# The second propagation of a graph kernel: block products in nine slots each, and chunks of dense blocks alone four slots earlier

### What does this kernel compute?

```python
def _graph_conv(x, W, edge_src, edge_dst, edge_weight, n_nodes):
    support = x @ W
    msg = support[edge_src] * edge_weight[:, None]
    return jax.ops.segment_sum(msg, edge_dst, num_segments=n_nodes)

h = relu(layernorm(x))
x = x + graph_conv(graph_conv(h, W1), W2)        # first and second propagation
h = relu(layernorm(x))
# edge_nn_r(S) = relu(relu(S @ W_rel[r].T + b_rel[r]) @ W_rel[r].T + b_rel[r])
msgs = where(rel == r, edge_nn_r(h[src]), 0)     # two relations
agg = segment_sum(msgs, dst)                     # third propagation
i, f, g, o = split(agg @ W_ih.T + b_ih + b_hh)
hn = sigmoid(o) * tanh(sigmoid(i) * tanh(g))
x = x + mlp(hn)                                  # 256 -> 128 -> 128 -> 256
```

### What was edited?

The first four products of the second propagation take nine slots each instead of ten, so the later ones begin one to four slots sooner. Nine of the ten chunks that rest on blocks alone start four slots sooner (chunk 15 stays in slot 65, which is behind the last quad). The loads of the kept blocks are issued behind other chunks' stores to follow. The work itself is the same.

```diff
--- before.py
+++ after.py
@@ -73,8 +73,8 @@
 Product = namedtuple("Product", "prop first slots place build")
 PRODUCTS = (Product(0, 10, 11, 0, 0), Product(0, 21, 11, 1, 1), Product(0, 32, 11, 0, 2), Product(0, 43, 10, 1, 3),
             Product(0, 53, 10, 0, 4),
-            Product(1, 4, 10, 0, 4), Product(1, 14, 10, 1, 3), Product(1, 24, 10, 0, 2), Product(1, 34, 10, 1, 1),
-            Product(1, 44, 10, 0, 0),
+            Product(1, 4, 9, 0, 4), Product(1, 13, 9, 1, 3), Product(1, 22, 9, 0, 2), Product(1, 31, 9, 1, 1),
+            Product(1, 40, 10, 0, 0),
             Product(2, 6, 15, 1, 5), Product(2, 21, 15, 0, 6), Product(2, 41, 14, 1, 7), Product(2, 55, 14, 0, 8))
 FIRST_SECOND = sum(product.prop == 0 for product in PRODUCTS)
 FIRST_THIRD = sum(product.prop < 2 for product in PRODUCTS)
@@ -94,7 +94,7 @@
 
 STARTS = ({4 * c + 5: c for c in range(15)}, {4 * c + 5: c for c in range(15)}, {4 * c + 9: c for c in range(0, 20, 2)})
 STARTS[0].update({23: 16, 35: 17, 39: 18, 47: 19, 55: 20, 62: 21, 63: 15, 64: 22, 65: 23, 66: 24})
-STARTS[1].update({19: 24, 27: 22, 31: 23, 35: 20, 39: 21, 47: 18, 51: 19, 55: 17, 59: 16, 65: 15})
+STARTS[1].update({15: 24, 23: 22, 27: 23, 31: 20, 35: 21, 43: 18, 47: 19, 51: 17, 55: 16, 65: 15})
 STARTS[2].update({69: 22, 77: 24, 88: 20})
 PAIRS = len(STARTS[2])
 ORDER = tuple(tuple(starts[q] for q in sorted(starts)) for starts in STARTS)
@@ -500,10 +500,10 @@
                     store_messages(n, c)
                     if n in (2, 3):
                         load_part(7, ((0, 2), (2, PIECES))[n - 2])
-                    if n in (6, 7):
-                        load_part(8, ((0, 2), (2, PIECES))[n - 6])
-                    if n in (11, 12):
-                        load_part(9, ((0, 2), (2, PIECES))[n - 11])
+                    if n in (5, 6):
+                        load_part(8, ((0, 2), (2, PIECES))[n - 5])
+                    if n in (9, 10):
+                        load_part(9, ((0, 2), (2, PIECES))[n - 9])
                 sp.wait_ge(messages_stored, 16 * CHUNKS)
                 load_messages(0)
                 for n, c in enumerate(ORDER[2]):
```

### Where does the old version spend its time?

One profiled execution on the slowest core, in us unless ns is written; L12 is line 12 of the kernel. 1 busy time (PEld: TensorE's weight loads), 2 busy tenths in 40 slices (PEclk: granted clock), 3 DMA queues, 4 the chain that ended last, 5 costly groups with the idle time before them and its releaser, 6 DMA issues.

```text
span 1184.1 us, 17881 instructions
## 1 busy us (share of the span) xinstructions
PE 978.1 (83%) x5722; PEld 725.5 (61%) x5722; DVE 625.9 (53%) x2401; ACT 291.8 (25%) x700; POOL 812.4 (69%) x858
## 2 busy tenths in 40 slices
PE   0578989899994698999999987698888689978766
PEld 0246767677772476777777765476566467756454
DVE  7686758676732233343334355967366656433331
ACT  4220131313111122223334363011311311212212
POOL 3777777777663777776667662777777777777770
PEclk9989989999997799999999999899999889999868
DMA  8536363633334335547363333433333553333431
GB/s 276 163 109 223 109 229 107 227 113 111 103 116 157 105 116 168 178 119 237 104 221 115 112 116 126 149 105 110 112 107 113 170 158 114 112 116 105 123 115 32
DMA packets 74362, 162.86 MB, mean 138 GB/s; under 512 B 15831, under 2 KB 44566, under 8 KB 73751
## 3 DMA queue, kind: packets, MB, share of 16 engines
q0 software_dynamic: 40320, 110.15, 31.4%
q1 hardware_dynamic: 33943, 51.49, 12.7%
HBM read 135.67 MB, written 25.91 MB: 136 GB/s over the span
## 4 chain that ended last, share of the span: by engine, by line
PE 70%; DVE 13%; issue 9%; ACT 5%; DVEq 2%; DMA 1%; SPq 0%; ACTq 0%
PE dense_ps L1552 25%; PE build_ps L1523 10%; PE quad_ps L1325 8%; PE window_ps L1339 7%; DVE sel L784 4%; DVE part L938 3%; PE ps_a L1369 2%; PE ps_a L1354 2%; PE ps_c L1392 2%; PE ps_b L1417 2%; PE ps_c L1403 2%; ACT rel_t L1151 2%; PE ps_a L1417 2%; PE ps_a L1403 2%; PE ps_c L1417 2%
## 5 line engine op out<-in xcount | busy, mean ns | idle before, releaser
L583 POOL DMA_INDIRECT rows<-table_messages,msg_idx x336 | 322.4, 960 | 128.3 <-issue 101.4
L1552 PE MATMUL dense_ps<-part,hid 128*128 128x256 f32 x1400 | 340.7, 389 | 8.0 <-DVE acc L956 4.3
L583 POOL DMA_INDIRECT rows<-table_mid,src_idx x252 | 238.3, 946 | 114.4 <-issue 70.6
L583 POOL DMA_INDIRECT rows<-table_hidden,src_idx x252 | 242.3, 962 | 94.8 <-issue 87.2
L1552 PEld LDWEIGHTS dense_ps<-part,hid 128*128 128x128 f32 x1400 | 268.2, 195 | 62.4 <-issue 22.1
L805 DVE TENSOR_TENSOR acc<-window_ps,acc 128x128 f32 x210 | 60.1, 286 | 343.4 <-PE window_ps L1339 343.4
L1086 ACT ACTIVATE spread_rows<-quad_ps 128x256 f32<-128x256 f32 x210 | 80.1, 382 | 588.8 <-PE quad_ps L1325 573.0
L1325 PE MATMUL quad_ps<-rows,sel 128*32 128x256 f32 x1680 | 142.5, 412 | 96.4 <-issue 72.2
L1523 PE MATMUL build_ps<-keyed,lo_hot 128*128 128x300 f32 x504 | 180.2, 459 | 19.4 <-DVE part L938 15.6
L938 DVE TENSOR_TENSOR part<-build_ps,part 128x300 f32 x252 | 116.9, 464 | 138.4 <-PE build_ps L1523 130.9
L1339 PEld LDWEIGHTS window_ps<-spread,spread_rows 128*128 128x128 f32 x840 | 131.8, 201 | 37.8 <-ACT spread_rows L1086 19.8
(11 more groups left out here) (190 smaller groups left out, 844.5 us busy)
## 6 DMA issues: line engine op xcount, KB each, us to landing
kept_parts<-part SPq DMA_DIRECT2D x3, 3200.0 KB, 11.8
part<-kept_parts SPq DMA_DIRECT2D x15, 640.0 KB, 6.6
hid<-table_messages SPq DMA_DIRECT2D x2, 3072.0 KB
table_messages<-out_rows SPq DMA_DIRECT2D x23, 256.0 KB
rows<-table_messages,msg_idx POOLq DMA_INDIRECT x336
rows<-table_hidden,src_idx POOLq DMA_INDIRECT x252
rows<-table_mid,src_idx POOLq DMA_INDIRECT x252
nodes<-x SPq DMA_DIRECT2D x5, 640.0 KB, 7.2
```

What stands on the lines that cost most here:

```text
L583: pool.indirect_dma_start(rows[:, slot, s, :], None, table[p][:, :], bass.IndirectOffsetOnAxis(ap=index, axis=0))\
L1552: last = nc.tensor.matmul(dense_ps[:, k * WINDOW:(k + 1) * WINDOW], hid[:, c, k * P:(k + 1) * P], parts[own.place][:, c, :], start=(c == 0 ...
```

### What were the times without the change?

| what | us |
|---|---|
| median of 3 runs (1187.85 to 1191.46) | 1189.46 |
| the profiled execution's own time | 1185.95 |
| its span | 1184.1 |
| TensorE busy (83% of the span) | 978.1 |
| GpSimd busy (69%) | 812.4 |
| VectorE busy (53%) | 625.9 |
| ScalarE busy (25%) | 291.8 |
| chain that ended last | TensorE 70%, VectorE 13%, issue 9%, ScalarE 5% |

### What happened to the run time?

New time over old: 0.9968, so close to no change.

The changed kernel takes 1185.24 us (median of 6 runs, 1183.73 to 1187.20) against 1189.12 us of the kernel before on the same chips (6 runs). The ratio is 0.9968 with a 95% interval of 0.9953 to 0.9984, that is 3.9 us less, between 1.9 and 5.6.

A forecast was written before the change was run, and what follows sets the result against it. Gathers were to set the pace early and in the light tail, TensorE between; slot 62 multiplies near 711.5 instead of 712.9 us, another 2 us come behind it: 1189.5 - 3.5 = 1186.0 us, between 1181.0 and 1191.0.

The forecast's parts named there:

- TensorE waits for gathers in the first third and the moved work fills the waits: Second propagation, first third: TensorE waits 8.4 us for gathers; some 6 of 15 us of moved work fall into that.
- Moved work is neutral for TensorE, so what isn't absorbed comes back at the end: Second propagation: no work removed; about 9 us of products and 6 us of a chunk move to before slot 50.
- From there TensorE alone could reach slot 62 in about 43 us: Second propagation, from slot 50, beginning near 664 us: TensorE without the gathers' limit would reach slot 62 in about 43 us.
- The gathers hold it to 47.5: Slots 50 to 62: gathers for slots 54 to 62 wait for buffers, nine times 5.0 us plus some 2.5 us.
- 2 us at the end, behind slot 62: End of second propagation: another 2 us saved, as slot 62 no longer holds an extra chunk's second products.
- The way to a slower kernel, transfers of the kept block holding TensorE up: Kept blocks load two slots apart, holding TensorE up another 4.1 us: kernel near 1193 us; chance of slower 0.13.

### Why the time fell by 3.9 us, and what the prediction had right and wrong

The main cause of the gain is that early waits of TensorE for gathered rows are filled with work that used to come later: in the first 23 of the 63 slots of the second propagation they took up 6.9 us of it. Most of what that brings is lost again, 4.6 us, by eight of the nine chunks that were moved. This is read from the second propagation, from its first multiplication of gathered rows (slot 0) to the first gather of the third.

**The size and direction: right, in part by luck.** 1186.0 us was forecast and 1185.24 measured, from a median of 1189.12 before. The forecast's 3.5 us were to come from the second propagation; in the traces it accounts for 2.0 us, at the edge of the measured interval of 1.9 to 5.6 us. The rest of the difference between the medians isn't located by one profile of each, and it makes the total look closer to the forecast than its parts are. By parts, the work ahead of slot 50 was forecast to make slot 50 9 us later and made it 9.0; the passage from slot 50 to 62 was to be some 10.5 us shorter and was 10.4; what follows was to be 2 us shorter and was 0.5.

**TensorE waits for gathers in the first third and the moved work fills the waits: right.** The waits of 400 to 520 us fell from 8.4 to 1.8 us, where 6 us less was forecast, and slot 50 began at 663.0 us, where 664 was forecast. That these waits are the gain was tested by taking half of the gathers away in both kernels. Then nothing is left to fill: the change makes slots 0 to 50 longer by 15.9 us and not by 9.0, and the second propagation 3.3 us longer instead of 2.0 shorter. (The medians of these two kernels, 1170.77 and 1172.30 us, lie 1.5 us apart, which their intervals don't tell from nothing; the comparison rests on the traces.) What the prediction didn't see is who fills the waits. Chunk 24 alone, started in slot 15 instead of 19, made the second propagation 4.9 us shorter (1183.43 us in all, ratio 0.9954, 0.9937 to 0.9971). It overlaps a wait of 4.13 us, at which a block was being read back from DRAM, and it also saves the slow clock after that wait: the clock granted there was 0.67, and five matmuls took 3.00 us instead of 2.32.

**Moved work is neutral for TensorE, so what isn't absorbed comes back at the end: wrong.** The prediction took about 15 us out of the last slots, 9 for products and 6 for a chunk, and put 15 us ahead of them. Ahead of slot 50 that is about what arrives, 15.9 us with half the gathers. From slot 50 to 62 only 10.9 us leave then, and 1.7 behind. Part of this is a slip in the sum: the removed chunk's last products lie behind slot 62's multiplication, yet the whole 6 us were subtracted from slots 50 to 62 and 2 us more behind them. The rest is that a chunk has two prices. Among products TensorE pays 5.8 us for one more in four slots (25.5 us against 19.7). In the last slots, where the removed chunk had stood, the passage from slot 50 to 62 is only 2.1 us shorter without it: TensorE now waits 1.2 us there for ScalarE's copies and 0.4 us for gathered rows, which it didn't before. With the eight other chunks put back to their old slots and the rest of the change kept, the second propagation took 346.7 us instead of 351.4, and the kernel 1181.73 us (ratio 0.9925, 0.9900 to 0.9949). So these eight moves cost 4.6 us. In the traces the whole is: chunk 24 alone -4.9, the nine-slot products and their loads on top -1.7, the eight chunks +4.6, together -2.0 us.

**"From there TensorE alone could reach slot 62 in about 43 us": wrong, and hidden by a number that fitted. The gathers hold it to 47.5: right, but by a hair.** Slots 50 to 62 took 47.6 us, and GpSimd gathered without a pause for them, so the gathers' limit is where it was forecast. But with half the gathers they still took 47.1, not 43, and the trace shows a single wait of 0.38 us for gathers, at slot 62. What else holds these slots is the chunk work, whose last two stages still fill slots 59 and 60, and ScalarE, whose clears of 1.25 us stand ahead of the copy that TensorE needs next. With the five clears moved behind the pass and the gathers of slots 54 to 62 halved, both at once, the slots took 44.6 us. The gathers' limit is real but almost level with the other one; it would have stopped a gain there and did not cause the loss.

**2 us at the end, behind slot 62: too high, and for a reason that was not foreseen.** From slot 62 to the first gather of the third propagation it is 17.9 us instead of 18.5. With half the gathers it is 16.8 instead of 18.5, so what the removed chunk had there is worth 1.7 us, near the forecast. In the profile of the changed kernel the granted clock fell to 0.66 from 713 to 718 us, two groups of matmuls took 1.76 and 1.92 us instead of 1.13 and 1.06, and so only 0.5 us of the 1.7 came. Why the clock fell there, and whether it does in every execution, stays open.

**The way to a slower kernel, transfers of the kept block holding TensorE up: not here, but close by.** With the products in nine slots and no chunk moved, the block came too late for its product: TensorE waited 3.0 us for it and then ran with a granted clock of 0.50, slot 22 took 12.1 us, and the kernel gained nothing that can be told (ratio 0.9995, 0.9985 to 1.0005). With chunk 24's start moved as well, and nothing else, slot 22 took 4.6 us. The change escapes this because chunk 24's store then comes early in the queue that also issues the load.

### What carries over to other kernels?

Ask where moved work arrives, not only where it leaves: one chunk cost 5.8 us in slots where TensorE was full and gave back under 3 us in slots that the copies of ScalarE also held. Fill the stretch that waits and stop there; here one move of nine shortened the second propagation more than the whole change did, 4.9 against 2.0 us in the traces (the intervals of the two ratios overlap; that of the whole change, 0.9953 to 0.9984, and that of the kernel without the eight other chunk moves, 0.9900 to 0.9949, don't). And where a transfer is issued behind another chunk's store, changing the order of chunks moves the transfer as well, so parts of such a change can't be judged one by one without looking at that queue.

### What did the runs show of the hardware that was not expected?

A wait of 3 to 4 us of TensorE costs more than itself. After 4.13 us of standing still the granted clock was 0.67 over the next 5 us, after a wait of 3.0 us it was 0.50, that is 1.2 GHz throughout, and ten records of product matmuls took 4.64 us instead of 2.32. Filling the first wait removed both costs.

The granted clock also fell without such a wait. Behind slot 62 of the changed kernel it was 0.66 over 5 us, after 3 us in which TensorE was busy for 1.48 and waited at most 1.14 us at a time. With half the gathers TensorE had been busy for 1.91 of 3.5 us there, with a wait of 1.59 us, and the clock stayed at 1.00; with the clears moved and the last gathers halved the same wait of 1.59 us was followed by products of 1.87 and 1.91 us, slow as in the changed kernel. The traces don't show what made the difference.

The gathers of the third propagation, 336 of the same instructions in the same order, took 423.1 to 426.3 us from the first to the last in the profiles of kernels that don't differ there. That spread of 3 us is as large as the effect of this change, so differences of this size have to be read stage by stage.
